# Second shifted-window attention block: the end of the step reordered on TensorE, ScalarE and GpSimd

### What does this kernel compute?

```python
def _swin_block(x, p, shift, rpi, amask):
    h = _layernorm(x, p['n1g'], p['n1b']).reshape(B, H, W, C)
    if shift > 0: h = jnp.roll(h, (-shift, -shift), axis=(1, 2))
    xw = _window_partition(h)                       # windows of 49 tokens, C = 64
    qkv = (xw @ p['qkv_w'].T + p['qkv_b'])...       # 8 heads of 8
    attn = jnp.einsum('bhnd,bhmd->bhnm', q * SCALE, k)
    attn = attn + p['rpb'][rpi]... + amask...
    attn = jax.nn.softmax(attn, axis=-1)
    o = jnp.einsum('bhnm,bhmd->bhnd', attn, v)...
    o = o @ p['proj_w'].T + p['proj_b']
    x = shortcut + unrolled(o)
    y = _layernorm(x, p['n2g'], p['n2b'])
    y = jax.nn.gelu(y @ p['w1'].T + p['b1'], approximate=False)
    return x + y @ p['w2'].T + p['b2']
```

### Which lines change?

In the second block (`k == 1`) the end of TensorE's step becomes: first norm's transposes, the third pair of scores (of the group that is next; before, the first piece of the following step), then the second norm's transposes. The following step begins with queries and keys, then the first feed-forward layer. ScalarE's list follows: `act_xt` before `act_exp(1, 1)` and `act_xt2` at the end; `act_qk` ahead of `act_gelu`. GpSimd's copy of the residual waits until the second norm of the group two before is complete. The first block's lists are the same as before.

```diff
         def pool_residual(pool, group):
             x_present(pool, group)
+            if k == 1:
+                after(pool, norms["ln2"]["chain"].sem, (group.g - 1) * LN_N)
             after(pool, x1_ready, group.g - 1)
...
             @block.tensor
                 def step(do):
-                    do(pe_scores, 0, 2)
-                    do(pe_up, -2)
-                    do(pe_qk, 1)
+                    if k == 0:
+                        do(pe_scores, 0, 2)
+                    if k == 0:
+                        do(pe_up, -2)
+                        do(pe_qk, 1)
+                    else:
+                        do(pe_qk, 1)
+                        do(pe_up, -2)
                     do(pe_probs_t, 0, 1)
                     do(pe_pv, 0, 0)
...
                     do(pe_down, -2)
                     do(pe_probs_t, 1, 0)
                     do(pe_pv, 0, 3)
-                    do(pe_xt2, -1)
-                    do(pe_xt, 2)
+                    if k == 1:
+                        do(pe_xt, 2)
+                        do(pe_scores, 1, 2)
+                        do(pe_xt2, -1)
+                    else:
+                        do(pe_xt2, -1)
+                        do(pe_xt, 2)
...
             @block.scalar
                 def step(do):
-                    do(act_gelu, -2)
-                    do(act_qk, 1)
+                    if k == 0:
+                        do(act_gelu, -2)
+                        do(act_qk, 1)
+                    else:
+                        do(act_qk, 1)
+                        do(act_gelu, -2)
                     do(act_exp, 0, 2)
                     do(act_pt, 0, 1)
...
                     do(act_pt, 1, 0)
-                    do(act_xt2, -1)
-                    do(act_exp, 1, 1)
-                    do(act_xt, 2)
+                    if k == 0:
+                        do(act_xt2, -1)
+                        do(act_exp, 1, 1)
+                        do(act_xt, 2)
+                    else:
+                        do(act_xt, 2)
+                        do(act_exp, 1, 1)
+                        do(act_xt2, -1)
```

### What did one profiled run look like?

One profiled execution on the slowest core, in us unless ns is written; L12 is line 12 of the kernel. 1 busy time (PEld: TensorE's weight loads), 2 busy tenths in 40 slices (PEclk: granted clock), 3 DMA queues, 4 the chain that ended last, 5 costly groups with the idle time before them and its releaser, 6 DMA issues. The chain is left out here.

```text
span 10249.4 us, 237126 instructions
## 1 busy us (share of the span) xinstructions
PE 8511.0 (83%) x80590; PEld 5737.5 (56%) x80590; DVE 5785.9 (56%) x16784; ACT 3560.9 (35%) x6946; POOL 4074.8 (40%) x6724
## 2 busy tenths in 40 slices
PE   7999999996889888888739978997997999365774
PEld 5666666664555555555526655665665666244442
DVE  7888888885666666666533333333333333355554
ACT  4555555553555555555401111111111111111332
POOL 4665556653555555555400101001001001377675
PEclk9999999997999999999869999998998999555886
DMA  0000000000000000000030000000000000111213
GB/s 7 13 12 11 13 13 11 11 13 14 12 14 15 15 16 16 16 15 17 11 124 2 2 3 2 2 2 3 2 2 3 2 2 2 30 42 37 101 52 132
DMA packets 335996, 207.76 MB, mean 20 GB/s; under 512 B 269670, under 2 KB 309802, under 8 KB 335530
## 3 DMA queue, kind: packets, MB, share of 16 engines
q1 hardware_dynamic: 295274, 114.14, 4.5%
q10 hardware_dynamic: 11328, 56.64, 1.4%
q0 software_dynamic: 28928, 30.08, 0.9%
HBM read 101.12 MB, written 125.31 MB: 22 GB/s over the span
## 5 line engine op out<-in xcount | busy, mean ns | idle before, releaser
L647 POOL TENSOR_SCALAR k_rows<-kt,head_mask 64x196 f32<-64x196 f32 x3840 | 1691.6, 458 | 1288.4 <-ACT kt L525 1234.6
L572 DVE TENSOR_REDUCE row_max<-bank 128x8 f32<-128x392 f32 x1024 | 576.0, 563 | 972.5 <-PE bank L451 960.8
L535 ACT COPY probs_t<-bank 128x512 f32<-128x512 f32 x1024 | 599.8, 586 | 1406.0 <-PE bank L462 1381.8
L451 PE MATMUL bank<-k_rows,q_rows 128*64 128x392 f32 x3840 | 1004.2, 547 | 4.9 <-POOL k_rows L647 4.5
L475 PE MATMUL bank<-v_blk,probs_t 128*64 128x18 f32 x16384 | 923.7, 214 | 1.7 <-DVE oa L598 1.7
L475 PEld LDWEIGHTS bank<-v_blk,probs_t 128*64 128x64 f32 x16384 | 821.6, 137 | 168.8 <-issue 160.2
L1521 POOL TENSOR_SCALAR f_d_ends<-f_dps,f_cnow 128x64 f32<-128x64 f32 x56 | 23.9, 442 | 1952.8 <-DVE f_dps L1435 1952.8
L371 POOL TENSOR_TENSOR ln_rstd<-ln_var,neghalf 128x4 f32<-128x4 f32 x512 | 519.3, 1014 | 574.8 <-DVE ln_var L348 574.8
L462 PE MATMUL bank<-ident,probs 128*128 128x128 f32 x4096 | 635.5, 278 | 63.2 <-ACT probs L529 62.8
L575 DVE TENSOR_TENSOR probs<-bank,row_max 128x392 f32<-128x392 f32 x1024 | 581.9, 568 | 106.5 <-DVE row_max L572 0.5
L420 PE MATMUL bank<-ident,ln_xn 128*64 128x128 f32 x2048 | 318.7, 293 | 361.3 <-DVE ln_xn L357 302.6
(11 more groups left out here) (377 smaller groups left out, 16958.7 us busy)
## 6 DMA issues: line engine op xcount, KB each, us to landing
seats<-zero ACTq DMA_DIRECT2D x32, 528.0 KB, 5.5
e_rows<-seats SPq DMA_DIRECT2D x128, 132.0 KB
first<-xo SPq DMA_DIRECT2D x256, 49.0 KB
xa<-shifted_in SPq DMA_DIRECT2D x256, 49.0 KB
second<-xo SPq DMA_DIRECT2D x256, 49.0 KB
answers<-zero ACTq DMA_DIRECT2D x14, 896.0 KB, 12.3
r_xg<-x_tokens SPq DMA_DIRECT2D x49, 256.0 KB
x_all<-x_tokens ACTq DMA_DIRECT2D x14, 896.0 KB
```

Of the source, the lines that this page charges most:

```text
L451: i = nc.tensor.matmul(ps_s[p % 2][HALF * half:HALF * half + HALF, 0:KEYS], q_rows[:, u, w, :], rows_of(group)[:, u, w, :, :].rearrange("p ...
L535: nc.scalar.copy(probs_t[:, p % 2, :, :].rearrange("p a b -> p (a b)"), ps_pt[p % 2][:, :]).then_inc(pt_ready, 1)
L572: nc.vector.tensor_reduce(row_max[:, p % 2, :], s, AX.X, ALU.max).then_inc(max_ready, 1)
L647: i = nc.gpsimd.tensor_scalar(rows_of(group)[0:C, u, windows, h, :], src_k, head_mask[:, h:h + 1], 1.0, ALU.mult, ALU.mult)
```

### How fast was the old version?

| | before |
|---|---|
| time, median of 3 runs | 10258.31 us (10256.11 to 10258.72) |
| profiled execution, its own time | 10251.14 us |
| span of its profile | 10249.4 us |
| busy share, TensorE / VectorE / GpSimd / ScalarE | 83% / 56% / 40% / 35% |
| mean granted TensorE clock | 0.912 of full speed |

### What did the forecast say?

TensorE was taken to set the second block's pace, with a 1.89 us wait each step. The step falls from 19.8 to 17.8 us, 2.0 us in some 125 steps, 250 us off: 10010 us, range 9940 to 10140.

### Faster or slower?

The edit saved 3.3% of the run time.

| | before | after |
|---|---|---|
| time, median of 4 runs | 10257.21 us (10252.93 to 10258.72) | 9920.67 us (9916.14 to 9923.85) |
| ratio to before | 1 | 0.9672, 95% interval 0.9655 to 0.9689 |
| profiled execution, its own time | 10251.14 us | 9923.85 us |
| span of its profile | 10249.4 us | 9922.1 us |
| granted TensorE clock, 2700 to 4500 us | 0.93 | 1.00 |

The kernel is 336.5 us faster. The time comes out of the second block: in the first block (60 to 2380 us) TensorE is busy 2209.99 us before and 2210.32 us after, both at a clock of 1.00. The last copy of an attention output (line 541) in the second block starts at 5084.0 us before and at 4752.5 us after, 331.5 us earlier.

A forecast was written before the change was run, and what follows sets the result against it.

The forecast's parts named there:

- The gap as the limit of the step: Second block: TensorE, busy 16.45 of 18.55 us, sets the pace; work already fed fills its 1.89 us end-of-step wait.
- The step at full clock: Second block: a step at full clock falls from 18.55 to about 17.2 us.
- the new wait for the exponential: Second block: TensorE's transposes wait for ScalarE's exponential, now behind table loads and GELU passes; charged 0.4 us.
- The clock: Second block: filling the gap ends most lower-clock stretches; 0.6 us a step of them kept, so 17.8 us for 19.8.
- case of an unmended clock: Second block: the clock stays unmended and 1.0 us is saved, 10130 us in all; no separate chance given.
- GpSimd beside the scaling: Second norm's scaling on VectorE: 1.22 us falls to near 0.45 us once GpSimd's copy and sum come behind it.
- The way to a slower kernel: Second block: chain behind later GELU exceeds TensorE's work by over 2 us, clock falls; 10310 us, chance of slower 0.07.

### Why the prediction found the step and missed the total

The main cause of the 336.5 us is that TensorE no longer stands idle at the end of the second block's step, and about half of the gain is the clock that came back with it. With matmuls that nobody reads put into the 1.89 us gap of the kernel before, and nothing else changed, the kernel took 10098.31 us against 10265.52 us beside it: 167 us for the clock alone (granted clock 0.93 to 1.00). The other half is the shorter step at full clock, from 18.55 to 17.22 us: 1.33 us in 128 steps, 170 us. Together 337 us.

- **The gap as the limit of the step: right.** The prediction said that TensorE sets the pace and that work already fed would fill its 1.89 us wait for the second norm. After the change that wait is gone, with TensorE's busy time in a step the same (16.45 and 16.48 us).
- **The step at full clock: right.** Forecast 17.2 us, measured 17.22 us. Inside the sum, the new wait for the exponential was charged with 0.4 us; it rose from 0.21 to 0.74 us a step, 0.53 us. 1.89 less 0.53 is 1.36 us, beside the 1.33 us measured. That the forecast fits to 0.02 us is in part luck: with 0.4 us charged, 17.2 us leaves 0.14 us of the old wait standing, which went too, and the new wait was larger by about as much.
- **The clock: the term that failed.** The prediction kept 0.6 us a step of the lower clock as a margin, and so forecast 17.8 us and 10010 us in all. The steps kept none of it: from 2700 to 4500 us the clock is 1.00, and three neighbouring steps are 17.22 us each. The 0.6 us in 128 steps are 77 us; with a mean step of 19.8 us falling to 17.2 us, and 128 steps for the forecast's 125, the sum is 2.6 x 128 = 333 us and 9924 us. The 9920.67 us lie just under the range's lower end of 9940 us. A hint at a smaller margin was in the profile before: the first block ran at a clock of 1.00 with TensorE busy 19.07 of 20.00 us, and the forecast step is busy 16.45 of 17.2 us. It is a hint only, since no run tells what idle time lowers the clock. The forecast's own case of an unmended clock (1.0 us a step, 10130 us) is also short of its sum, since 18.55 less 17.2 is 1.35 us; no reason was given for the difference.
- **GpSimd beside the scaling: the size right, its worth in the new order small.** The prediction expected the scaling to fall from 1.22 to near 0.45 us once GpSimd's copy and sum ran behind it; it fell to 0.43 us. In the old order that wait alone gave 207 us (10058.31 us). In the new order it is hardly needed: without it the kernel took 9938.86 us, a ratio of 0.9681 (0.9665 to 0.9697) beside 0.9672 (0.9655 to 0.9689) for the whole change, and its steps are 0.1 us longer on average. The parts don't add up, since both act on the same gap.
- **The way to a slower kernel**, ScalarE's later GELU leaving TensorE over 2 us without work: the wait is there, but 0.74 us long, and the clock didn't fall. With the swap of queries and keys against the feed-forward layer undone, that wait is 0.22 us, but one of 0.74 us for a copy takes its place, and the kernel took 9971.04 us, ratio 0.9715: the swap itself pays.

What the runs don't tell: whether it is the one gap of 1.89 us or the idle time of the step as a whole that lowered the clock, since the filling took away both. Nor was the moved pair of scores tried apart from the moved transposes; with GpSimd held back, the scaling has ended (4007.50 us) before those scores begin (4007.58 us).

### What carries over to other kernels?

Where TensorE sets the pace and each round has one idle gap in which it waits for another engine, price the gap twice: its own length, and the lower clock in the matmuls behind it; compare a round at full clock with the mean round (here 18.55 and 19.8 us) and where another stage of the same kernel with as little idle time runs at full clock, let the range reach to the case in which the clock comes back wholly, in place of keeping half of the difference as a margin. Matmuls that nobody reads, put into the gap, measure the second price by itself. Two remedies for the same wait, a shorter chain (207 us alone) and work moved into it (327 us alone), are not to be added: together they gave 337 us. Read the length of the steps beside the time of the kernel: with the new order but GpSimd not held back, the steps were 0.1 us longer on average, which the times alone did not tell from noise.

### What did the runs show of the hardware?

A gap of 1.89 us in a step of some 20 us was followed, in 73 of 89 steps (those of 20.1 us and more), by a stretch at the lower of TensorE's two levels (1.2 in place of 2.4 GHz): the same transposes took 1.76 and 1.03 us in neighbouring steps of the kernel before. From the end of the gap before the 1.76 us, the granted clock of three stretches was 0.55, 0.77 and 1.00:

```profile
4027.50:4030.00 2.50, 2.39 (x10) 0.55 0.36 80
4030.00:4032.50 2.50, 2.50 (x8) 0.77 0.17 46
4032.50:4035.00 2.50, 2.50 (x26) 1.00 0.01 4
```

The length of the gap alone does not say which step falls: each of the 89 had 1.9 us of it. With the gap cut to 1.05 to 1.10 us, 37 of 97 steps still fell (clock 0.96), some behind either length: transposes of 1.89 us behind 1.09 us and of 1.76 us behind 1.05 us (at 3968.72 us), of 1.03 us behind both. In the changed kernel, and with queries and keys put back behind the feed-forward layer, the step's longest wait was some 0.74 us, and with the new order but GpSimd not held back it was 0.89 us in every other step; in these three the stage's clock was 1.00. The Trainium skill, page "TensorE: Matmul & The Clock Gate", section "A second HAM failure mode: psum-queue depth-cycling", tells of a kernel in which TensorE paused briefly between groups of matmuls often enough for the clock to go back and forth between its levels; the traces here agree, with mean granted clocks of 0.93 and 0.96 in the second block of the two kernels with the gap (the one before, and the one with GpSimd held back alone) and 1.00 in the four without it.

A VectorE product with two inputs in SBUF (a 128x256 tile and a 128x4 tile that is repeated along it) took 1.22 us while GpSimd copied and summed tiles beside it, and 0.43 us with GpSimd held back. The Trainium skill, page "GPSIMD Engine Reference", section "8. Key points", says that GpSimd shares its SBUF interfaces with VectorE and that VectorE's instructions with two SBUF inputs contend for them; the trace agrees, and puts the cost at 0.8 us for this one product.
